# C rows of the state-space scan by transfer, and 20 of its products on GpSimd

## The edit

In M the C rows come like the B rows, by transfer from DRAM into a ring of four SBUF tiles `cs`; `b_d` now holds B and C. VectorE's product in M reads `cs` and not the PSUM bank, and TensorE's `spread_c` is gone from M (it stays for the six steps in T and for `tail`). The 36 stack rows are issued two at a time between the row loads of M. In `tail`, for 20 of the 32 steps, GpSimd makes the product of group 1 from a C row that a transfer brought; VectorE makes the rest from the bank, as before. The descriptor ring of the transfers is given a size (`dynamic_dma_scratch_size=4096`).

```diff
-    b_d = nc.dram_tensor("b_d", [NST, N], F32, kind="Internal").ap()
+    b_d = nc.dram_tensor("b_d", [2 * NST, N], F32, kind="Internal").ap()
+        cs = [sb(f"cs{i}", [P, HALF]) for i in range(RING)]
+        pool_steps = [t for t in range(2 * NST) if (t % 4 != 0 if t < 20 else t % 2 == 1) and t > 1]
...
 # SyncE
+            def load_c(b1, t):
+                tb, n_ = divmod(t, NST)
+                if t >= RING:
+                    sp.wait_ge(S["hc_r"], nth("hc_r", 2 * (b1 * 2 * NST + t - RING) + 1))
+                    settle(sp)
+                sp.dma_start(cs[t % RING][:, :], b_d[NST + n_:NST + n_ + 1, tb * HALF:(tb + 1) * HALF].broadcast_to([P, HALF]))\
+                    .then_inc(S["c_in"][t % RING], 16)
...
-                    for s in range(2):
-                        for a in range(2):
-                            stack(a, s)
...
                     for t in range(RING, EARLY):
                         load_b(b1, t, bs[t % RING][:, :])
+                        load_c(b1, t)
+                        for d in range(2 * (t - RING), min(36, 2 * (t - RING) + 2)):
+                            stack_row(d)
...
 # GpSimd, tail
+                    pool.tensor_tensor(hc[1][n_ % 2][:, :], hs[1][n_ % 2][:, :], row[:, :], ALU.mult).then_inc(S["hp_r"], 1)
...
                         if t + 1 < 2 * NST:
                             make(None, b1, t + 1, g)
+                    if t in pool_steps:
+                        times_c(t)
...
 # TensorE, M
-                    if len(ts) > 0:
-                        spread_c(b1, ts[0], bank(4))
...
-                    if len(ts) > 1:
-                        spread_c(b1, ts[1], bank(4))
...
 # VectorE
-                dve.tensor_tensor(hc[g][n_ % 2][:, :], hs[g][n_ % 2][:, :], bank(4), ALU.mult).then_inc(S["hc_r"], 1)
+                dve.tensor_tensor(hc[g][n_ % 2][:, :], hs[g][n_ % 2][:, :], c_row, ALU.mult)\
+                    .then_inc(S["hc_r"], 2 if pool_c(b1, t_) else 1)
...
                     times_c(b1, t, 0)
-                    times_c(b1, t, 1)
+                    if not pool_c(b1, t):
+                        times_c(b1, t, 1)
...
-    nc = bacc.Bacc("TRN2", target_bir_lowering=False, num_devices=1)
+    nc = bacc.Bacc("TRN2", target_bir_lowering=False, num_devices=1, dynamic_dma_scratch_size=4096)
```

More of the change, by code:

```diff
@@ L180, in program @@
         S["b_in"] = [sem(f"b_in{i}") for i in range(RING)]
+        S["c_in"] = [sem(f"c_in{i}") for i in range(RING)]
         block = ctx.enter_context(nc.Block())
@@ L310, in steps, with pool_c, pool_c_row, spread @@
             return range(-(-e * EARLY // (2 * EXPERTS)), -(-(e + 1) * EARLY // (2 * EXPERTS)))
+        pool_steps = [t for t in range(2 * NST) if (t % 4 != 0 if t < 20 else t % 2 == 1) and t > 1]
+        def pool_c(b1, t):
+            return isinstance(b1, int) and b1 == B - 1 and t in pool_steps
+        def pool_c_row(t):
+            k = pool_steps.index(t)
+            return k, cs[k % RING], S["c_in"][k % RING], 16 * ((B - 1) * len(range(k % RING, EARLY, RING)) + k // RING + 1)
+        def spread(b1, t):
+            if isinstance(b1, int) and b1 == B - 1:
+                return b1 * (2 * NST - EARLY) + t + 1
+            return b1 * (2 * NST - EARLY) + t - EARLY + 1
         def product_made(w, n_, g):
@@ L391, in stack, with stack_row @@
             def stack(a, s):
[L393 to L398, removed]
+                for d in range(9):
+                    stack_row(s * 18 + a * 9 + d)
+            def stack_row(d):
+                s, d = divmod(d, 18)
+                a, d = divmod(d, 9)
+                j, r = divmod(d, 3)
+                src = parts_d[a, j, s * HPS * DH:(s + 1) * HPS * DH, :].rearrange("(h c) t -> c h t", c=DH)
+                row = ((j * 3 + r) if a == 0 else (r * 3 + j)) * DH
+                dst = qs[s % 2][row:row + DH, :, :] if a == 0 else ks[s % 2][row:row + DH, :, BAND:BAND + N]
+                sp.dma_start(dst, src).then_inc(S["stack_in"], 16)
             def load_b(b1, t, dst):
@@ L434, in store_b @@
                 settle(sp)
-                sp.dma_start(b_d, bc[0:NST, :]).then_inc(S["b_out"], 16)
+                sp.dma_start(b_d, bc[0:2 * NST, :]).then_inc(S["b_out"], 16)
                 sp.wait_ge(S["b_out"], b1 * 16 + 16)
@@ L439, in store_b @@
                     load_b(b1, t, bs[t % RING][:, :])
+                if not (isinstance(b1, int) and b1 == B - 1):
+                    for t in range(RING):
+                        load_c(b1, t)
             def M(b0, b1):
@@ L444, in M @@
                         edge_rows()
-                    for s in range(2):
-                        for a in range(2):
-                            stack(a, s)
+                    if b1 is None:
+                        for d in range(36):
+                            stack_row(d)
                 if b1 is not None:
@@ L493, in T, with load_pool_c @@
                     sp.dma_start(dst.rearrange("o (i p) d -> p (o i) d", p=P), x1[:, :, :]).then_inc(S["o_out"], 16)
+            def load_pool_c(t):
+                tb, n_ = divmod(t, NST)
+                k, row, loaded, _ = pool_c_row(t)
+                if k >= RING:
+                    sp.wait_ge(S["hp_r"], k - RING + 1)
+                    settle(sp)
+                sp.dma_start(row[:, :], b_d[NST + n_:NST + n_ + 1, tb * HALF:(tb + 1) * HALF].broadcast_to([P, HALF])).then_inc(loaded, 16)
             def tail(b1):
+                for t in pool_steps[:RING]:
+                    load_pool_c(t)
                 for t in range(RING, 2 * NST):
                     load_b(b1, t, bs[t % RING][:, :])
+                    if t in pool_steps[RING:]:
+                        load_pool_c(t)
                 for h in range(2):
@@ L705, in gated_half, with times_c @@
                         pool.tensor_tensor(u[:, g, 0:HALF], y[g][:, :], sres[:, g, 0:HALF], ALU.mult).then_inc(S["yg_r"], 1)
+                def times_c(t):
+                    tb, n_ = divmod(t, NST)
+                    w = (b1 * 2 + tb) * NST + n_
+                    k, row, loaded, count = pool_c_row(t)
+                    pool.wait_ge(loaded, count)
+                    pool.wait_ge(S["h_s"], nth("h_s", 2 * w + 1))
+                    pool.wait_ge(S["y_r"], nth("y_r", 2 * (w - 2) + 1))
+                    pool.tensor_tensor(hc[1][n_ % 2][:, :], hs[1][n_ % 2][:, :], row[:, :], ALU.mult).then_inc(S["hp_r"], 1)
                 for t in range(2 * NST):
@@ L1491, in add @@
                     for g in range(2):
-                        pe.wait_ge(S["hc_r"], nth("hc_r", 2 * ((b1 * 2 + tb) * NST + n_) + g))
+                        if g == 1 and pool_c(b1, t):
+                            pe.wait_ge(S["hp_r"], pool_steps.index(t) + 1)
+                        else:
+                            pe.wait_ge(S["hc_r"], nth("hc_r", 2 * ((b1 * 2 + tb) * NST + n_) + g))
                         pe.matmul(bank(2 * tb + g), ident[:, :], hc[g][n_ % 2][:, :], start=False, stop=(n_ == NST - 1)).then_inc(S["y_r"], 1)
@@ L1736, in scan @@
                     dve.wait_ge(S["carry_r"], b1 * 2 * NST + 2 * (t - 2) + g + 1)
+                if g == 1 and pool_c(b1, t - 2):
+                    dve.wait_ge(S["hp_r"], pool_steps.index(t - 2) + 1)
                 tb, n_ = divmod(t, NST)
@@ L1746, in times_c @@
                     return
+                t_ = t
                 tb, n_ = divmod(t, NST)
@@ L1749, in times_c @@
                 dve.wait_ge(S["h_s"], nth("h_s", 2 * t + g))
-                dve.wait_ge(S["cc_p"], t + 1)
+                if isinstance(b1, int) and b1 == B - 1:
+                    dve.wait_ge(S["cc_p"], spread(b1, t_))
+                    c_row = bank(4)
+                else:
+                    dve.wait_ge(S["c_in"][t_ % RING], 16 * (b1 * len(range(t_ % RING, EARLY, RING)) + t_ // RING + 1))
+                    c_row = cs[t_ % RING][:, :]
                 dve.wait_ge(S["y_r"], nth("y_r", 2 * (t - 2) + g))
-                dve.tensor_tensor(hc[g][n_ % 2][:, :], hs[g][n_ % 2][:, :], bank(4), ALU.mult).then_inc(S["hc_r"], 1)
+                dve.tensor_tensor(hc[g][n_ % 2][:, :], hs[g][n_ % 2][:, :], c_row, ALU.mult)\
+                    .then_inc(S["hc_r"], 2 if pool_c(b1, t_) else 1)
             def M(b0, b1):
@@ L1871, in late_times_c @@
                     dve.wait_ge(S["h_s"], nth("h_s", 2 * t + g))
-                    dve.wait_ge(S["cc_p"], t + 1)
+                    dve.wait_ge(S["cc_p"], spread(b1, EARLY + k))
                     dve.wait_ge(S["y_r"], nth("y_r", 2 * (t - 2) + g))
@@ L2053 @@
     "std0_r", "std1_r", "xn0_r", "xn1_r", "link0", "link1", "dBu0_r", "dBu1_r", "ln0", "ln1", "q_scale",
-    "q_round", "den_r", "g_p", "a_p", "cc_p", "settled", "section", "h_s", "st_tr", "rowset",
+    "q_round", "den_r", "g_p", "a_p", "cc_p", "settled", "section", "h_s", "hp_r", "st_tr", "rowset",
     "pad", "rowdma", "stack_in", "x_in", "hi_r", "mid_r", "lo_r", "b_out", "part_out", "nmT_r", "mp_out", "mp_in", "pv_p",
```

## What the kernel has to compute

```python
dA  = exp(delta[..., None] * A)
dBu = delta[..., None] * u[..., None] * Bm[:, :, None, :]
def step(h, inp):
    dA_t, dBu_t, C_t = inp
    h = dA_t * h + dBu_t
    y_t = einsum('bdn,bn->bd', h, C_t)      # 256 channels, 16 states
    return (h, y_t)
```

## The kernel as it stood

| what | value |
|---|---|
| time, median of 3 | 1497.9 us (1496.92 to 1503.99) |
| profiled execution | 1488.87 us, span 1487.1 us |
| TensorE products, busy | 1295.5 us, 87% |
| VectorE, busy | 1126.6 us, 76% |
| ScalarE, busy | 756.0 us, 51% |
| GpSimd, busy | 689.7 us, 46% |
| chain that ended last | TensorE 65%, VectorE 15%, issue 10% |

### One profiled run, no edit

One profiled execution on the slowest core, in us unless ns is written; L12 is line 12 of the kernel. 1 busy time (PEld: TensorE's weight loads), 2 busy tenths in 40 slices (PEclk: granted clock), 3 DMA queues, 4 the chain that ended last, 5 costly groups with the idle time before them and its releaser, 6 DMA issues.

```text
span 1487.1 us, 26914 instructions
## 1 busy us (share of the span) xinstructions
PE 1295.5 (87%) x9132; PEld 780.9 (53%) x9132; DVE 1126.6 (76%) x1975; ACT 756.0 (51%) x1164; POOL 689.7 (46%) x564
## 2 busy tenths in 40 slices
PE   5999987997999989998999888995999988886667
PEld 4566664734555566734555466733555566633334
DVE  5433545667999787768999687765899887749998
ACT  3422152566776254567775264466687253544333
POOL 2400000017998153327997154315899344316784
PEclk9999999999999999999999999998999999998889
DMA  7020011024110121024110122025110013011111
GB/s 209 23 65 1 15 36 36 2 72 107 50 47 19 31 53 47 16 79 108 50 44 14 33 48 51 16 73 99 49 44 30 15 37 64 16 31 64 57 57 36
DMA packets 54513, 72.28 MB, mean 49 GB/s; under 512 B 8052, under 2 KB 25356, under 8 KB 54324
## 3 DMA queue, kind: packets, MB, share of 16 engines
q1 hardware_dynamic: 52720, 69.63, 17.7%
q10 hardware_dynamic: 1652, 0.88, 0.3%
HBM read 61.36 MB, written 9.04 MB: 47 GB/s over the span
## 4 chain that ended last, share of the span: by engine, by line
PE 65%; DVE 15%; issue 10%; ACT 5%; DMA 2%; POOL 2%; DVEq 0%; SPq 0%; ACTq 0%; POOLq 0%
PE ps L1128 17%; PE ps L1280 10%; PE ps L1142 4%; PE ps L1438 4%; PE ps L1422 4%; PE ps L1424 3%; PE ps L1317 2%; PE ps L1322 2%; DVE negmax L1815 2%; DVE x_in L1741 2%; PE ps L1471 2%; PE ps L1150 2%; DVE hc L1752 2%; PE ps L1493 2%; DVE x L1776 2%
## 5 line engine op out<-in xcount | busy, mean ns | idle before, releaser
L1128 PE MATMUL ps<-xnT,w1T 128*128 128x512 f32 (+1 forms) x768 | 376.0, 611 | 18.2 <-ACT sa L791 11.8
L587 POOL TENSOR_TENSOR dBu<-du,bs 128x512 f32<-128x512 f32 x220 | 282.6, 1293 | 49.7 <-DMA bs<-b_d 24.4
L1280 PEld LDWEIGHTS ps<-w2T,hT 128*128 128x128 f32 (+1 forms) x1536 | 192.5, 195 | 92.2 <-issue 61.8
L1280 PE MATMUL ps<-w2T,hT 128*128 128x128 f32 (+1 forms) x1536 | 197.9, 280 | 23.6 <-DVE x L1776 22.5
L897 ACT ACTIVATE ps<-delta,A_s 128x512 f32<-128x512 f32 x220 | 150.2, 689 | 115.5 <-DVE x_in L1741 89.6
L1765 DVE TENSOR_TENSOR hT<-sa,ps 128x512 f32<-128x512 f32 (+1 forms) x192 | 130.4, 679 | 99.3 <-PE ps L1128 78.2
L1128 PEld LDWEIGHTS ps<-xnT,w1T 128*128 128x128 f32 (+1 forms) x768 | 130.0, 185 | 143.5 <-issue 103.7
L791 ACT ACTIVATE sa<-ps 128x512 f32<-128x512 f32 (+1 forms) x192 | 110.2, 594 | 156.7 <-PE ps L1128 156.0
L943 ACT ACTIVATE pt<-ps 128x1024 f32<-128x1024 f32 x128 | 129.9, 1021 | 88.7 <-PE ps L1424 88.7
L1815 DVE TENSOR_REDUCE negmax<-ps 128x4 f32<-128x768 f32 x128 | 120.0, 956 | 36.4 <-PE ps L1322 35.7
L577 POOL TENSOR_TENSOR y<-y,hc 128x512 f32<-128x512 f32 x96 | 121.8, 1269 | 28.8 <-DVE hc L1752 28.1
(11 more groups left out here) (304 smaller groups left out, 2338.1 us busy)
## 6 DMA issues: line engine op xcount, KB each, us to landing
bs<-b_d SPq DMA_DIRECT2D x110, 256.0 KB, 3.2
qs<-parts_d SPq DMA_DIRECT2D x144, 64.0 KB
ks<-parts_d SPq DMA_DIRECT2D x144, 64.0 KB
parts_d<-part SPq DMA_DIRECT2D x8, 768.0 KB, 3.6
hb<-b_d SPq DMA_DIRECT2D x12, 256.0 KB, 3.6
x_in<-in_L_attn_x SPq DMA_DIRECT2D x4, 512.0 KB, 4.9
att<-b_d SPq DMA_DIRECT2D x6, 256.0 KB, 4.4
out<-x SPq DMA_DIRECT2D x3, 512.0 KB, 3.2
```

The lines of the kernel that those rows point to most:

```text
L587: pool.tensor_tensor(dBu[g][n_ % 2][:, :] if t < last(b0) else late_product(n_, g), du[:, g, tb * HALF:(tb + 1) * HALF], bs[n_ % RING][:, ...
L1128: pe.matmul(bank((2, 6)[k % 2] if gate else k % 2)[0:m, :], w1T[:, k // 3, gate * F + f0:gate * F + f0 + m], xnT[:, BAND + tb * HALF:BAND ...
L1280: t = pe.matmul(out_bank(tb, e)[:, s * P:(s + 1) * P], hT[e % 2][0:m, c, s * P:(s + 1) * P], w2T[0:m, e, c, :], start=(c == 0), stop=(c == 2))
```

## A guess before measuring

The prediction took VectorE, GpSimd and TensorE as nearly full in M, and VectorE in the last section. Sum: 1,498 + 28 for three M sections - 8 for the last section = 1,518 us, range 1,475 to 1,555.

## Measured

The edit cost 3.2% of the run time.

The changed kernel took 1542.98 us (median of four, 1540.67 to 1544.97) against 1497.41 us before: a ratio of 1.0315, 95% interval 1.0243 to 1.0387. It is slower by about 46 us.

What follows compares the result with a forecast made beforehand.

Steps and rivals of the forecast that it cites:

- The main cause: In M, products with C reading two SBUF operands collide with GpSimd's products: up to 0.95 us a step on each engine.
- start-up wait: At the start of M, GpSimd waits for a B row behind queued stack rows: 6.2 us, most of it removed.
- The charge for a step: In M, a step goes from 5.7 to 6.35 us, as not every product meets a GpSimd product in full.
- The halving: In M, a 512-column product costs VectorE up to 0.47 us more, from 1.225 against 2.173 us for 1,024 columns.
- The sum for M: Three M sections: 165 us against 155 each, less a little for the freed TensorE, together plus 28 us.
- The last section: Last scan alone: 20 products of 0.677 us leave VectorE, 13.5 us at most; 8 us counted as saved.
- the other outcome: Whole kernel: engines rarely collide, start-up waits give 18 us, last section 13, about 1,468 us; faster by over 0.5%: 0.22.

## Review

### Why the prediction was right in its direction and short in its size

**The main cause holds.** The forecast said that a product whose second operand moves from PSUM to SBUF would collide with GpSimd's products, and that this would outweigh the TensorE work and the start-up wait that go. With that operand alone put back into PSUM, every transfer kept, the kernel took 1479.1 us and not 1543.0, and the three M sections, where the experts run beside the scan, 455 us and not 513. With the operand alone moved to SBUF in the kernel before, it took 1549.4 us against 1501.9 on the same chip, and M 530 us against 490. So the collision costs M 58 us by the first pair and 41 by the second, and it is why the changed kernel is slower, by 46 us, and not faster.

The rest of the change in M is a gain. Without the collision M took 455 us, against 477 in the profile before and 490 in a run that left M as it was; GpSimd's start-up wait for a B row, gone after the change, was 24.4 and 34.5 us in these two. TensorE's spreading of the C rows went at the same time, and no run separates the two. Part of the collision's cost may run through TensorE, too: its products in an M section were busy 142 to 143 us at a mean granted clock of 0.92 to 0.93 of full speed after the change, and 132 to 135 us at 0.97 to 0.99 with the operand back in PSUM. This was not separated either.

The Trainium skill, page "SBUF — State Buffer", section "Who interferes with whom", states that a VectorE instruction with two SBUF inputs contends with a GpSimd instruction that reads SBUF, and that one with at most one SBUF input, outside the two-port modes, does not. The trace agrees: in M the product took 0.90 and 1.27 us with two SBUF inputs and 0.66 and 0.68 with one, and the scan, which reads one SBUF tile and at most a single column besides, stayed at 1.20 to 1.27 us throughout. The page also says that whoever issues first has the shared ports for the whole instruction and the other blocks. The trace shows starts and not issues, and by starts it agrees in most cases. In M the 84 GpSimd products that started behind a VectorE product still at work took 1.70 to 1.74 us and not 1.27. Of the 95 that started ahead of the product they met, 71 took at most 1.28 us; the other 24 took 1.65 to 2.26, such as one with 0.44 us of lead that took 1.65.

**The charge for a step was too low.** The forecast halved the loss of one 1,024-column product, 0.95 us, to at most 0.47 for 512 columns, so at most 0.95 us a step on each engine; it charged 0.65 of that, since not every product meets a GpSimd product in full. VectorE's two products of a step grew by 0.24 and 0.59 us, 0.83 together, and GpSimd's four operations by 18 us over 26 steps, 0.69. Between the run with the operand back in PSUM and the changed kernel a section grew by 19.4 us in the mean, 0.75 a step. It followed VectorE, whose busy time in a section rose from 137.5 to 159 us; GpSimd's wait for VectorE's products in the first one hardly moved, 18.7 and 19.6 us. So the step that failed is this charge. The halving failed as well: the second product lost more than 0.47 us in the mean, and the longest took 1.09 us more than the shortest. That the two together stayed below 0.95 is owed to the first, which met no GpSimd instruction in 30 of 78 cases.

**The sum for M came near by luck.** The forecast charged the three sections 48 us for collisions (165 us each against 149 without the start-up wait), took back 20 for the wait and TensorE's work, and said plus 28. The collision cost 58 by the run with the operand back in PSUM. The gain was 22 to 35, since the forecast took the start-up wait of the first section, 6.2 us, for all three, and the third alone waited 13.6. So M grew by 36 us between the two profiles, and by 24 against a run that left M as it was.

**The last section was forecast with the wrong sign.** It was to save 8 of the 13.5 us of 20 VectorE products; it became 3.7 us longer, 156.9 us, and with the last section changed alone it took 157.3. The forecast looked at GpSimd's load and at the operands that it owes the next scan, but not at what else VectorE does there. Its quantising operations run from SBUF to SBUF, and most of them used to fall where GpSimd was idle, waiting for them. GpSimd was busy 102 of 153 us before and 131 of 157 after, and it no longer waits there: 10.8 us of such operations became 23.3. With six products only, placed after the quantising, those operations kept their durations and the section fell to 151.1 us. Another 2.4 us of the section are VectorE's wait for a B product of GpSimd; the few that are left were not traced.

**The price of the other outcome was near by luck, too.** The forecast gave 1,468 us if the engines rarely collide, with 18 us from the start-up waits and 13 from the last section. Without the collision in M the kernel took 1479 us, 23 less than the kernel before on the same chip. But M gave 22 to 35 us there, and the last section cost 4 and gave nothing.

### What to carry to other kernels

Before a VectorE operand is moved from PSUM to SBUF to relieve TensorE, look at what GpSimd does in that stretch: here the two were then no longer independent. A single operation of the same form that meets GpSimd somewhere in the trace shows that there is a price, on both engines. Do not scale it with the columns: VectorE lost 0.95 us on 1,024 columns, up to 1.09 on 512, and 1.10 on 44. Before work is moved to GpSimd, list the operations of VectorE that ran in its idle time, since some of them may pay for it. Moving transfers to where the consumer needs them cost M nothing that shows, and start-up waits of 24 to 35 us went with it. A change made of several parts should be taken apart and timed part by part.

### What was not expected of the hardware

A very small operation pays most. In the last section VectorE's TENSOR_SCALAR on 128x44 elements went from 0.186 to 1.287 us, while the three quantising operations on 128x704 lost 0.37 to 0.94 us each. A TENSOR_REDUCE on 128x704 beside them, also from SBUF to SBUF, stayed (0.876 and 0.878), and so did a RECIPROCAL (0.428). In the timeline of the changed kernel, VectorE first, then GpSimd:

```profile
1432.51 0.88 DVE L337 TENSOR_REDUCE w2T<-w1T 128x44 f32<-128x704 f32 x1
1433.42 1.27 DVE L338 TENSOR_SCALAR w2T<-w2T 128x44 f32<-128x44 f32 x1
...
1432.14 1.28 POOL L767 TENSOR_TENSOR hc<-xn,cs 128x512 f32<-128x512 f32 x1 [0.26 <-DVE xn L1806]
1433.38 2.49 POOL L640 TENSOR_TENSOR dBu<-du,bs 128x512 f32<-128x512 f32 x2
```

The small operation starts 0.04 us behind a GpSimd product (the last line holds two of them) and lasts about as long as that product does, whereas the reduction runs through beside GpSimd. And in M the added traffic cost nothing that shows: with the transfers of the C rows kept and the operand back in PSUM, the DMA engines' share there was 0.39 and not 0.19, and the M sections were the shortest of all runs, 151 to 153 us.
